# Router logits through the score and attention products of a gated cross-attention and expert kernel

## What was changed

W_gate's eight columns are put behind the keys of each block (in DRAM, prepared with the turned keys) and behind the queries of each block (in SBUF). The score product is then 108 x 369: it holds, beside the scores, x_norm @ W_gate and keys @ W_gate. The latter rows are copied with the probabilities, turned with them, and three small products of the probabilities with them give attention @ W_gate. With the row means, the standard deviations and the column sums of W_gate, VectorE forms the logits of the second norm out of these, directly behind that norm. The turn of the normed rows and its logit products are gone, `choose` moves one step forward, the choice of block s-1 now stands in step s, and the zeros of the output's spare rows are stored behind the bias loads instead of ahead of them.

```diff
-            ("kT0", [P, KD, KV], F32), ("kT1", [P, KD, KV], F32), ("qT", [P, KD, Q], F32),
+            ("kT0", [P, KD, KVE], F32), ("kT1", [P, KD, KVE], F32), ("qT", [P, KD, QE], F32),
...
+            sp.dma_start(wg[:, :, :], w_gate).then_inc(s_gate, 16)
             load_keys(0, (0,))
...
-            sp.wait_ge(s_const, 1)
-            for t in range(HALVES):
-                (the store of zeros)
             sp.wait_ge(s_hn, B)
             sp.wait_ge(s_hstore, 16 * len(X_PARTS))
             load_bias(0)
             load_bias(1)
+            sp.wait_ge(s_const, 1)
+            for t in range(HALVES):
+                (the store of zeros)
...
+            def sum_gate():
+                pe.wait_ge(s_gate, 16)
+                for k in range(KD):
+                    mm = nc.tensor.matmul(gate_ps, ones_f[:, :], wg[:, k, :], start=(k == 0), stop=(k == KD - 1))
+                mm.then_inc(s_gate_sum, 1)
...
             def attend(b, first=0, end=ATT):
...
+                    for a, (_, rows) in enumerate(KV_T):
+                        nc.tensor.matmul(gate_ps, probsT[0:rows, a, 0:Q], probsT[0:rows, a, Q:QE], start=(a == 0),
+                                         stop=(a == LAST))
...
             turn_queries(0)
             for s in range(B):
                 scores(s)
-                if s >= 3:
-                    ranks(s - 3)
+                if s >= 2:
+                    ranks(s - 2)
...
-                if s >= 2:
-                    turn_hidden(s - 2)
                 if s >= 1:
                     attend(s - 1)
                 if s + 1 < B:
                     turn_queries(s + 1)
+                turn_probs(s)
                 if s >= 2:
-                    logits(s - 2)
-                turn_probs(s)
-                if s >= 3:
-                    slots(s - 3)
+                    slots(s - 2)
...
             def exponentials(b):
                 act.wait_ge(s_negmax, b + 1)
...
-                nc.scalar.activation(probs[:, :], score_ps, ACT.Exp, bias=neg_max[:, :], accum_out=prob_sum[:, :]
+                first = Q // 32 * 32
+                nc.scalar.activation(probs[first:QE, :], score_ps[first:QE, 0:KV], ACT.Copy).then_inc(s_keys, 1)
+                act.wait_ge(s_keys, b + 1)
+                nc.scalar.activation(probs[0:Q, :], score_ps[0:Q, 0:KV], ACT.Exp, bias=neg_max[:, :], accum_out=prob_sum[:, :]
                                      ).then_inc(s_probs, 1)
...
+            def query_part(b):
+                dve.wait_ge(s_scores, b + 1)
+                nc.vector.tensor_scalar(from_query[b % 2][:, :], score_ps[0:Q, KV:KVE], std[b % 2][:, 0:1], None,
+                                        ALU.mult)
...
             def add_attention(b):
...
+                nc.vector.scalar_tensor_tensor(out=from_both[:, :], in0=gate_ps, scalar=coef[:, 0:1],
+                                               in1=from_query[b % 2][:, :], op0=ALU.mult, op1=ALU.add)
...
             def choose(b):
-                dve.wait_ge(s_logit_ps, b + 1)
-                nc.vector.tensor_tensor(logit[:, :], logit_ps, bg[0:Q, :], ALU.add).then_inc(s_logit, 1)
-                dve.wait_ge(s_logit, b + 1)
+                now, then = mean_var[(b + 3) % 4], mean_var[b % 4]
+                link(nc.vector.tensor_tensor(mean_gap[:, :], then[:, 1, 0:1], now[:, 0, 0:1], ALU.subtract))
+                link(nc.vector.scalar_tensor_tensor(out=centred[:, :], in0=gate_sum[:, :], scalar=mean_gap[:, 0:1],
+                                                    in1=from_both[:, :], op0=ALU.mult, op1=ALU.add))
+                link(nc.vector.scalar_tensor_tensor(out=logit[:, :], in0=centred[:, :], scalar=inv_std[:, 0:1],
+                                                    in1=bg[0:Q, :], op0=ALU.mult, op1=ALU.add))
                 link(nc.vector.max(out=top[:, :], in_=logit[:, :]))
...
             for s in range(B):
-                if s >= 3:
-                    choose(s - 3)
+                query_part(s)
                 row_max(s)
...
                 norm(s + 2, last, 0 if s >= 1 else 1, 2 if s + 2 < B else 1)
+                if s >= 1:
+                    choose(s - 1)
```

More of the change, by code:

```diff
@@ L31, in gated_block @@
     HB = H // 2
+    QE = Q + E
+    KVE = KV + E
     N_TOK = B * Q
@@ L74, in gated_block @@
         expert_no = sb("expert_no", [Q, TOP_K, E])
+        ones_f = sb("ones_f", [P, Q])
+        gate_sum = sb("gate_sum", [Q, E])
         tok_far = sb("tok_far", [Q, B])
@@ L97, in gated_block @@
         stats = sb("stats", [Q, 2, 2, 6])
-        mean_var = sb("mean_var", [Q, 2, 2])
+        mean_var = [sb(f"mean_var{r}", [Q, 2, 2]) for r in range(4)]
+        std = [sb(f"std{r}", [Q, 1]) for r in range(2)]
         var_eps = sb("var_eps", [Q, 2])
@@ L108, in gated_block @@
         coef = sb("coef", [Q, 1])
+        from_query = [sb(f"from_query{r}", [Q, E]) for r in range(2)]
+        from_both = sb("from_both", [Q, E])
+        centred = sb("centred", [Q, E])
+        mean_gap = sb("mean_gap", [Q, 1])
         logit = sb("logit", [Q, E])
@@ L170, in gated_block @@
         att_ps = ps[0][0:Q, 0:D]
-        hT_ps = [ps[1][:, 0:512], ps[1][:, 512:1024]]
-        logit_ps = ps[1][0:Q, 512 + 400:512 + 400 + E]
+        gate_ps = ps[1][0:Q, 512:512 + E]
         qT_ps = [ps[2][:, 0:512], ps[1][:, 0:512]]
-        score_ps = ps[2][0:Q, 512:512 + KV]
+        score_ps = ps[2][0:QE, 512:512 + KVE]
         slot_ps = ps[3][:, 0:COLS]
-        probsT_ps = ps[3][:, 512:512 + len(KV_T) * Q]
-        rank_ps = ps[3][0:Q, 512 + 304:512 + 304 + E]
-        count_ps = ps[3][0:Q, 512 + 320:512 + 320 + E]
+        probsT_ps = ps[3][:, 512:512 + len(KV_T) * QE]
+        rank_ps = ps[3][0:Q, 512 + 328:512 + 328 + E]
+        count_ps = ps[3][0:Q, 512 + 344:512 + 344 + E]
         over_ps = ps[0]
@@ L189, in gated_block @@
         s_const = sem("const_ready")
+        s_gate = sem("gate_loaded")
+        s_gate_sum = sem("gate_summed")
+        s_gate_read = sem("gate_sum_read")
+        s_gate_q = sem("gate_among_queries")
         s_params = sem("params_loaded")
@@ L207, in gated_block @@
         s_scores = sem("scores_ready")
+        s_keys = sem("key_parts_ready")
         s_negmax = sem("neg_max_ready")
@@ L271, in hidden @@
             return out[0:N_TOK, :].rearrange("(b q) d -> q b d", q=Q)[first:end], x_all[first:end, :, :]
-        FIRST_CHUNKS = {3: (0,), 4: (1,), 5: (2,), 6: (3,), 7: (4, 5), 8: (6, 7)}
+        FIRST_LOADS = {3: (0,), 4: (1,), 5: (2,), 6: (3,), 7: (4, 5), 8: (6, 7)}
+        FIRST_CHUNKS = {4: (0,), 5: (1,), 6: (2,), 7: (3, 4, 5), 8: (6, 7)}
         def chunks(n):
@@ L322, in _ @@
                     load_keys(b + 1)
-                for k in FIRST_CHUNKS.get(b + 1, ()):
+                for k in FIRST_LOADS.get(b + 1, ()):
                     load_weights(0, k)
@@ L333, in _ @@
                 sp.dma_start(*hidden(first, end)).then_inc(s_hstore, 16)
+            sp.wait_ge(s_hn, B)
+            sp.wait_ge(s_hstore, 16 * len(X_PARTS))
+            load_bias(0)
+            load_bias(1)
             sp.wait_ge(s_const, 1)
@@ L361, in turn_queries @@
                     mm.then_inc(s_qT, 1)
+            def sum_gate():
[3 more added lines that the diff above has]
+                mm.then_inc(s_gate_sum, 1)
             def scores(b):
                 pe.wait_ge(s_qTe, 2 * b + 2)
+                if b == 0:
+                    pe.wait_ge(s_gate_q, 1)
                 for k in range(KD):
@@ L372, in turn_probs @@
                 pe.wait_ge(s_probs, b + 1)
-                if b >= 3:
-                    pe.wait_ge(s_rank_read, b - 2)
+                if b >= 2:
+                    pe.wait_ge(s_rank_read, b - 1)
                 for a, (first, rows) in enumerate(KV_T):
-                    mm = nc.tensor.transpose(probsT_ps[0:rows, a * Q:(a + 1) * Q], probs[:, first:first + rows],
-                                             ident[0:Q, 0:Q])
+                    mm = nc.tensor.transpose(probsT_ps[0:rows, a * QE:(a + 1) * QE], probs[:, first:first + rows],
+                                             ident[0:QE, 0:QE])
                 mm.then_inc(s_pT, 1)
@@ L387, in attend @@
                         pe.wait_ge(s_h, b)
+                    else:
+                        pe.wait_ge(s_gate_read, 1)
+                    for a, (_, rows) in enumerate(KV_T):
+                        nc.tensor.matmul(gate_ps, probsT[0:rows, a, 0:Q], probsT[0:rows, a, Q:QE], start=(a == 0),
+                                         stop=(a == LAST))
                 for i in range(first, end):
@@ L392, in attend @@
                     rows = KV_T[a][1]
-                    mm = nc.tensor.matmul(att_ps[:, n * 512:(n + 1) * 512], probsT[0:rows, a, :],
+                    mm = nc.tensor.matmul(att_ps[:, n * 512:(n + 1) * 512], probsT[0:rows, a, 0:Q],
                                           ctx_t[b % 2][0:rows, a, n * 512:(n + 1) * 512],
@@ L397, in attend @@
                     mm.then_inc(s_att, 1)
```

(72 more changed lines are left out.)

32 lines of the change are left out of this document (9 added, 23 removed).

## The computation

```python
# x (8, 100, 1024), ctx (8, 361, 1024), W_gate (1024, 8), W_e (8, 1024, 1024), float32
def reference(x, ctx, g_xattn, g_ffn, W_gate, b_gate, W_e, b_e):
    q = layernorm(x)
    att = softmax(einsum('bqd,bkd->bqk', q, ctx)) @ ctx
    x = x + tanh(g_xattn[0]) * att
    h = layernorm(x)
    _, top_idx = top_k(h @ W_gate + b_gate, 2)
    y_all = relu(einsum('bsd,edh->bseh', h, W_e) + b_e)
    y = take_along_axis(y_all, top_idx[..., None], axis=2).mean(axis=2)
    return x + tanh(g_ffn[0]) * y
```

## Where the time went without the edit

| what | value |
|---|---|
| runs, median (lowest to highest) | 344.61 us (342.31 to 344.61) |
| profiled execution: its time, its span | 344.43 us, 342.3 us |
| busy: TensorE, its weight load, VectorE, ScalarE, GpSimd | 316.7, 233.4, 203.3, 122.7, 76.4 us |
| score products L368, 8 blocks | 41.2 us |
| attention products L393, 8 blocks | 42.8 us |
| expert products L460 | 82.9 + 80.4 + 79.2 us |
| chain that ended last | PE 67%, DMA 22%, DVE 4%, issue 2% |
| DRAM read, written | 73.63, 16.52 MB |

### One profiled run, no edit

One profiled execution on the slowest core, in us unless ns is written; L12 is line 12 of the kernel. 1 busy time (PEld: TensorE's weight loads), 2 busy tenths in 40 slices (PEclk: granted clock), 3 DMA queues, 4 the chain that ended last, 5 costly groups with the idle time before them and its releaser, 6 DMA issues.

```text
span 342.3 us, 4344 instructions
## 1 busy us (share of the span) xinstructions
PE 316.7 (93%) x1510; PEld 233.4 (68%) x1510; DVE 203.3 (59%) x434; ACT 122.7 (36%) x165; POOL 76.4 (22%) x95
## 2 busy tenths in 40 slices
PE   5878799999999999969999999999999999999960
PEld 4533466565665588848887888888888888888850
DVE  2308258677668888954787766755176675753220
ACT  2403434625534558012544525515031551331000
POOL 6001111201203210311333521530121333111130
PEclk9999999999999999999999999999999999999995
DMA  7899999999958799769999999898469989644142
GB/s 222 330 276 306 362 284 369 335 315 381 388 199 294 247 401 332 211 212 274 333 314 358 352 359 342 225 386 264 61 184 349 267 216 389 198 61 65 11 80 31
DMA packets 25115, 90.57 MB, mean 265 GB/s; under 512 B 2912, under 2 KB 3936, under 8 KB 25084
## 3 DMA queue, kind: packets, MB, share of 16 engines
q1 hardware_dynamic: 15628, 57.19, 48.6%
q0 software_dynamic: 6320, 21.14, 24.7%
q10 hardware_dynamic: 3136, 11.83, 10.0%
HBM read 73.63 MB, written 16.52 MB: 263 GB/s over the span
## 4 chain that ended last, share of the span: by engine, by line
PE 67%; DMA 22%; DVE 4%; issue 2%; POOL 1%; SPq 1%; ACT 1%; POOLq 0%; DVEq 0%
PE ps L460 41%; PE ps L368 9%; PE ps L393 9%; DMA out_rows<-x_all 7%; DMA kT<-in_ctx_cols 6%; DMA out_rows<-y,dst_token 3%; DMA xg<-hn_rows,src_token 3%; PE ps L443 3%; DMA bias<-in_L_ffn_b_e 2%; PE ps L414 2%; PE ps L405 1%; PE ps L359 1%; DVE x_all L811 1%; DMA x_all<-in_x 1%; DVE stats L760 1%
## 5 line engine op out<-in xcount | busy, mean ns | idle before, releaser
L460 PE MATMUL ps<-wh,xh 128*128 128x512 f32 x256 | 82.9, 400 | 0.1
L460 PE MATMUL ps<-wl,xh 128*128 128x512 f32 x256 | 80.4, 393 | 0.3 <-issue 0.3
L460 PE MATMUL ps<-wh,xl 128*128 128x512 f32 x256 | 79.2, 393 | 0.0
L903 DVE TENSOR_TENSOR wl<-raw,wh 128x1024 fp32r<-128x1024 f32 x64 | 75.5, 1217 | 5.5 <-ACT wh L653 5.5
L653 ACT ACTIVATE wh<-raw 128x1024 fp32r<-128x1024 f32 x64 | 63.5, 1051 | 16.9 <-DMA raw<-in_L_ffn_W_e 14.8
L460 PEld LDWEIGHTS ps<-wl,xh 128*128 128x128 f32 x256 | 48.0, 188 | 11.4 <-issue 0.7
L460 PEld LDWEIGHTS ps<-wh,xl 128*128 128x128 f32 x256 | 47.9, 188 | 10.5
L460 PEld LDWEIGHTS ps<-wh,xh 128*128 128x128 f32 x256 | 46.5, 188 | 9.4 <-issue 0.5
L1085 POOL DMA_INDIRECT out_rows<-y,dst_token x15 | 29.5, 1966 | 101.8 <-DVE y L917 79.4
L656 ACT ACTIVATE xh<-ps 128x1024 fp32r<-128x1024 f32 x16 | 16.4, 1024 | 95.7 <-PE ps L443 95.7
L368 PE MATMUL ps<-kT,qT 128*100 128x361 f32 x128 | 41.2, 471 | 5.4 <-DMA kT<-in_ctx_cols 4.4
(11 more groups left out here) (122 smaller groups left out, 239.3 us busy)
## 6 DMA issues: line engine op xcount, KB each, us to landing
raw<-in_L_ffn_W_e SPq DMA_DIRECT2D x64, 512.0 KB, 9.9
kT<-in_ctx_cols SPq DMA_DIRECT2D x16, 722.0 KB, 14.4
ctx<-in_ctx ACTq DMA_DIRECT2D x8, 1024.0 KB, 12.4
bias<-in_L_ffn_b_e SPq DMA_DIRECT2D x8, 512.0 KB, 9.9
ctx<-in_ctx ACTq DMA_DIRECT2D x8, 420.0 KB, 15.4
hn_rows<-hn POOLq DMA_DIRECT2D x8, 384.0 KB, 7.3
out_rows<-x_all SPq DMA_DIRECT2D x1, 3072.0 KB
x_all<-in_x SPq DMA_DIRECT2D x7, 384.0 KB
```

Of the source, the lines that this page charges most:

```text
L460: mm = nc.tensor.matmul(into[:, n * HB:(n + 1) * HB], rows[:, k, :], weights[:, k, n * HB:(n + 1) * HB], start=(k == 0 and c == first), st ...
L903: nc.vector.tensor_tensor(wl[e % 2][:, k, :], raw[e % 2][:, k, :], wh[e % 2][:, k, :], ALU.subtract).then_inc(s_wl, 1)
```

## On the chip

The edit saved 0.60% of the run time.

| | kernel before | changed kernel |
|---|---|---|
| median (lowest to highest) | 343.08 us (341.14 to 346.88), 20 runs | 341.63 us (337.72 to 344.57), 20 runs |
| ratio to before, 95% interval | | 0.9940 [0.9917, 0.9963] |
| profiled execution, span | 344.43, 342.3 us | 341.75, 340.0 us |
| TensorE, VectorE busy | 316.7, 203.3 us | 310.8, 209.9 us |

The changed kernel is 0.6% faster, about 2 us, where 7.5 us were forecast. The medians in the table are of all executions and lie 1.45 us apart; the ratio leaves out, of either kernel, the executions over 1.5% slower than its fastest one (six of 20 of the changed kernel).

A forecast was written before the change was run, and what follows sets the result against it. TensorE was taken to pace the attention from the third block on, with a chain of transfers behind it. Six blocks' 6.5 us plus 2 us in the expert stage minus 1 us gave 7.5 us: 337 us, range 332.5 to 342.5 us.

The forecast's parts named there:

- The saving of a block: Attention from the third block on: about 1.1 us less TensorE time of 13.28 us a block, 6.5 us over six blocks.
- The turn of the normed rows and their logit products: TensorE work that each attention block loses: 0.74 us for the turn and 1.34 us for eight logit products.
- the small products: TensorE work added to each attention block: three pairs of small products, 0.50 us.
- the wait for the turned queries: Ahead of each block's scores: TensorE waits an estimated 0.3 us for the queries' copy, no longer covered by logit products.
- eight more columns: Score product of each attention block: eight columns added, estimated at 0.11 us from 4.93 us for 361 columns.
- wider keys and a fuller queue: Key transfers: keys 2% wider and a full DMA queue cost about 1 us against the gain.
- it starts 6.5 us earlier with the attention: Behind the attention: the chain of transfers moves up by the six blocks' saving, 6.5 us.
- the chain of transfers behind the attention: Expert stage: hidden store 22.4 us, biases, first add, gather 11.4 us, which TensorE just met at 180.7 us.
- The freed work at the start of the expert stage: Start of the expert stage: the last two blocks' turns and logits, 4.2 us, leave; about 2 us of them count.
- The zeros of the spare rows: Transfers behind the attention: zeros no longer stand ahead of the biases, put at 2 us.

## Afterwards

### Why the prediction was right or wrong

The direction was right, and 341.63 us lies within the range of 332.5 to 342.5, near its upper end. The size was not: 7.5 us were forecast and 2 us measured, and those 2 us came from something that the prediction doesn't mention, so that the right direction was luck.

**The main cause of the measured outcome is where the tensors lie in SBUF.** The change drops one tensor of 3,200 bytes a partition and adds 768 bytes of small ones, so that weights and results of the expert stage move. The kernel before, with nothing but its large tensors moved to those addresses, took 0.9949 [0.9922, 0.9976] of its time; the changed kernel took 0.9940 [0.9917, 0.9963]. The changed kernel with its tensors moved back took 0.9995 [0.9954, 1.0035]. In the traces the expert tiles of 48 products take 10.90 or 10.93 us at the new addresses and up to 11.15 us at the old ones, whichever instructions run, and the stretch from the sixth tile's turn to the end, where the change alters nothing, takes 151.4 us at the new addresses with either kernel's instructions and 153.3 us (old instructions) and 153.1 us (new ones) at the old. The change itself is worth nothing that these runs can measure; at the old addresses a gain of up to 0.5% or a loss of up to 0.35% stays possible.

**The saving of a block was mis-sized.** I forecast 1.1 us less of the 13.28 us that a block of the attention takes on TensorE; it takes 12.64 us (scores at 47.56 and 60.20), 0.64 us less. The turn of the normed rows and their logit products, 2.08 us, did go; the small products took 0.53 us for an estimate of 0.50, and the wait for the turned queries 0.31 us for 0.3. But the score product went from 4.93 to 5.24 us, not by 0.11: I had priced eight more columns and not the eight more rows of the loaded operand, whose loads went from a median of 167 to 173 ns, 16 to a block. If they count in full, that makes another 0.1 us, and the last 0.1 us stays unexplained. The rank products, which had been hidden but for 0.05 us, take up to 0.26, and the attention product 5.24 for 5.16. The 1 us that I set against the gain for wider keys and a fuller queue no run shows alone; what the trace shows is one wait of 0.45 us for the seventh block's keys, which the kernel before doesn't have.

**The start was left out.** The column sums of W_gate, 1.33 us, stand ahead of the first query turn; first scores began 1.6 us later, at 11.59 us, and ran 1.8 us longer as the clock was at the lower level. The third block's keys were asked for at 19.65 instead of 16.26 us and their wait ended 1.6 us later. With the sums moved behind the first scores everything from the third block on stood 2.1 to 2.6 us earlier, in an execution in which the clock didn't fall either. Most of that was the clock: over the seven traces with the changed instructions the last block's scores started at 96.14 and 96.21 us where it didn't fall at the start, and between 98.55 and 101.72 us in the five where it did (100.00 and 99.05 us in the two traces with the old instructions, where it never fell there). So what the change wins by the last scores hangs on the execution by more than the 2 us that were measured.

**The step that failed is "it starts 6.5 us earlier with the attention"**: that the chain of transfers behind the attention moves up by six blocks' savings. By the last block's scores 1.3 us were left of the saving (98.69 for 100.00 us), and by the last block's sum, the addition of its attention to its rows, nothing (120.44 for 120.31); the sixth tile, behind the transfers, was turned 0.2 us earlier (180.53 for 180.69). In the last step of the attention VectorE is the engine that everything waits for: it splits three chunks of weights in that step instead of two, and makes the choice directly behind the norm. With the splits put back at their old steps, the stretch from the last scores to the last sum took 21.07 us instead of 21.75, against 20.31 before; that the rest comes from the new small operations and the new place of the choice is argued from the trace and not shown by a run.

**The freed work at the start of the expert stage counted for nothing.** The last two blocks' turns and logits, 4.2 us, leave the first expert tile, and I let 2 us of them count. TensorE stands there until the third tile's rows have been gathered, at 148.36 us (148.69 before), behind a store of 13.03 us and a gather of 8.01 us that start with the last norm. With 3.93 us of needless transposes put in ahead of that point the kernel took 340.65 us, no more than without. The zeros of the spare rows, stored behind the bias loads instead of ahead of them, I had put at 2 us more. The biases were indeed asked for 4.1 us sooner (140.31 for 144.41), but VectorE starts on the first tile's result only behind the split of the third tile's rows (152.46 us; 152.02 before), so the first add was issued at 155.34 us (154.90 before), and the gather behind it, for which the sixth tile waited before, at 168.92 (169.29).

**What was right:** the transfers behind the attention bound the stage. With 2.8 MB of the store of the hidden rows left out, the stretch from the last sum to the sixth tile took 53.7 us instead of 60.1 and the kernel 338.37 us. What they cost one another was sized wrongly even after the result: holding the hidden store until the normed rows had landed made the store of the normed rows 4.68 us long instead of 13.03, but the kernel took 348.24 us, because the gather then met the hidden store, and the zeros, the first add and a later gather stood behind it.

### What to carry to other kernels

Before a saving on the busiest engine is multiplied by the number of blocks, follow it to the next thing that all engines wait for: here the last step of the pipeline, on another engine, and a store and gather behind it. Work that is taken out ahead of a wait for a transfer makes the waits longer (here 7.6 us for 3.3 between the last scores and the third tile), and may cost clock; putting needless work back is a cheap test for it. When a change adds or drops tensors, time the old instructions at the new addresses before the gain is put down to the change, above all if the trace shows unchanged products running faster.

### What the runs showed of the hardware

- The same fp32r products of 128 x 512 ran at two paces, pairs 0.453 or 0.467 us apart at a granted clock of 1.00, and which tiles were slow went with the SBUF addresses. The weights of even experts had moved by 768 bytes and those of odd experts by 2,432 the other way (3,200 less 768); which of the tensors matters, and why, was not tried.
- The clock fell to the lower level at about 12 us in the changed kernel (0.50 and 0.65 in two stretches of 2 us, scores of the first block of 6.92 us). In two of its six variants it did not (5.24 us); in the other four the scores of both the first and the second block took 6.8 to 6.9 us. In two of those four the row of the granted clock reads 1.00 from 12 to 22 us, although the first block's scores took 6.82 and 6.86 us there: the time of a known product tells more than that row. What decides the fall stays open.
- The length of the wait before it does not tell alone whether the clock falls: behind 4.02 us for gathered rows it read 0.52 from 150 to 152 us (changed kernel), behind 2.57 us it stayed at 1.00 (kernel before); behind 1.77 us for a weight split it read 0.51 from 128 to 130 us in the changed kernel, and stayed at 1.00 behind the same 1.77 us with the store of the hidden rows held back.
- A store of 0.4 MB took 4.68 us with a store of 3.2 MB held back and 13.03 us beside it. In the last 2 us before it landed the DMA engines were busy for a share of only 0.13, so a few late parts held up everything that waited; whether they were parts of this store or of the large one, which had ended by 140.31 us too, was not looked at.
